# A DLRM tower on one core: first loads in another order, the last spread on three queues, and layer 1's dense part ahead of it

## The chip, the core and the metric

One core of a Trainium2 chip runs the kernel. It has TensorE (PE, matmuls, with its weight loads PEld), VectorE (DVE), ScalarE (ACT), GpSimd (POOL) and SyncE (SP); the last one only issues transfers here. ScalarE and GpSimd can issue transfers too. The metric is the device time in microseconds: the median of several runs. One more execution is taken by the profiler, and its trace gives every time below.

## The reference

2048 samples, 26 embedding tables with rows of 128 numbers, one dense vector of 128 per sample, all in fp32:

```python
e = stack([tbl_t[ids[:, t]] for t in range(26)], axis=1)
combined = concatenate([dense[:, None, :], e], axis=1)          # 27 vectors of 128
pairs = einsum('bfd,bgd->bfg', combined, combined)[:, iu0, iu1]  # 351 products
h = concatenate([dense, pairs, dense], axis=1)                   # 607 numbers
h = maximum(h @ W_top1 + b_top1, 0)      # 512
h = maximum(h @ W_top2 + b_top2, 0)      # 256
y = h @ W_top3                           # 1
```

Ten of the tables have 1000 rows; the others have 1000, 1250, 12500 or 125000.

## The kernel before

**Turns and blocks.** The batch is cut into 8 turns of 256 samples (`SPAN`), each of two blocks `b` of 128. Turn by turn the kernel brings the 27 vectors of each sample into `vecT` (a vector's 128 numbers on the partitions), multiplies each sample's vectors with each other (the gram), and runs the three layers.

**Two ways to look a row up.** Ten small tables (`LOOKUP_TABLES`) stay in the core and are looked up by matmul. ScalarE copies a turn's ids into a PSUM bank (`spread_ids`, two tables at a time, banks `psI[0]` and `psI[1]`); VectorE compares them with row numbers (`make_onehot`, 128 x 2048, three buffers); TensorE multiplies table by onehot (`look_up`), in two parts, `table_high` and `table_low`, that add up to the fp32 table. The split is made in the first turn: ScalarE writes the rounded part (`high_item`) and copies the raw table into the bank pair `psM` (`raw_to_bank`), VectorE subtracts (`low_table`). Tables 0 to 3 (`RAW`) are used raw in turn 0 and split later. The other sixteen tables are gathered by GpSimd, row by row with an indirect transfer (L291, one table and one block a time, 32 a turn), transposed by TensorE in packs of four (`transpose`), and copied by ScalarE or VectorE (`pack`).

**Gram, spread, layers.** The gram matmuls (L355) write the banks `psT` and `psG`. ScalarE and VectorE copy them to `gsb`, and nine small transfers (`spread_triple`, heights 2, 5, 8, 11, 14, 18, 20, 24 and 26 rows of 1536 bytes) lay the products of a block out on 128 partitions as `terms`, three columns; a fourth (`COLS`) holds the dense vector, loaded by `load_dense`. `high_terms` (ScalarE) and `low_terms` (VectorE) split the terms. Layer 1 (`layer1`) makes 12 matmuls for each of four chunks `c` of 128 outputs: four columns, and for each high x high, high x low and low x high. Then come `relu1`, layer 2 (`layer2`, 16 matmuls), `relu2`, layer 3 and the store of `y`. The layers of turn m run inside turn m + 1; those of the last turn run alone at the end.

**What sets the order.** Each engine has its own program, written by hand in the order in which it runs, and waits for semaphores. Nothing is scheduled by a tool. SyncE issues the first loads in the order ids of tables 0 and 1, all indices `idx` of the gathers (1 KB a partition), table 0, ids of tables 2 and 3, tables 2 to 5, and so on (L209 to L231); ScalarE issues table 1 first. GpSimd's first gather waits for `idx`. In the last turn SyncE issues the first five transfers of block 1 and ScalarE the other four (L699 to L702).

## Time and profile before

| | us |
|---|---|
| median of 3 runs | 374.34 (374.29 to 374.74) |
| the profiled execution | 373.74 |
| its span, first to last instruction | 371.9 |
| PE busy | 343.0 (92%) |
| POOL busy | 251.6 (68%) |
| DVE busy | 249.8 (67%) |
| ACT busy | 194.9 (52%) |

The span is what the trace covers; the time of an execution has 1.8 us around it. Matmuls overlap, so a busy PE tells that matmuls were queued, not that each ran at its best. Idle time of an engine that nobody waits for costs nothing, so one reads who waited for whom, and above all in the first turn and after the last, where PE isn't busy all the time.

### The profile page before, as it was taken

Reading aid. Unit: us, or ns where it says so; the run is one execution under the profiler, and the core shown is the slowest. Engines: PE = TensorE matmul, PEld = TensorE weight load, DVE = VectorE, ACT = ScalarE, POOL = GpSimd, SP = SyncE. Lnnn points to the kernel's source line nnn. Section 1 sums busy time; section 2 is a strip of 40 time slices with the busy share of each in tenths; the row PEclk is TensorE's granted clock in tenths of the full one; section 3 lists DMA queues with packets and bytes.
Section 4 is the critical chain, followed back from the end, with each engine's and each line's share of the span. In section 5 each row is a group of like instructions: output and inputs, shape, how many; then the busy total and the mean of one; then the engine's idle time right before and its main releaser. Section 6 shows DMA issues by size and latency. Waiting matters only on the chain.

```text
span 371.9 us, 10104 instructions
## 1 busy us (share of the span) xinstructions
PE 343.0 (92%) x4128; PEld 325.1 (87%) x4128; DVE 249.8 (67%) x187; ACT 194.9 (52%) x345; POOL 251.6 (68%) x268
## 2 busy tenths in 40 slices
PE   0998775999999999999999999999999999999667
PEld 0897775999899998999899999999899999999565
DVE  3799586979279664969389645978398737933210
ACT  2589855474445653474446544474447444554322
POOL 2777778877777777777777777777777777771000
PEclk9999898999999999999999999999999999999969
DMA  6995413242233513342332523342333423221000
GB/s 241 393 365 145 115 55 108 62 121 82 78 90 94 148 57 101 96 125 80 89 89 86 141 65 96 99 139 60 106 99 93 111 66 102 59 63 39 10 15 0
DMA packets 22816, 38.89 MB, mean 105 GB/s; under 512 B 6921, under 2 KB 11665, under 8 KB 22801
## 3 DMA queue, kind: packets, MB, share of 16 engines
q1 hardware_dynamic: 14316, 21.24, 18.0%
q0 software_dynamic: 8192, 16.79, 16.6%
q10 hardware_dynamic: 292, 0.67, 0.5%
q8 instruction: 8, 0.13, 0.1%
q14 instruction: 8, 0.06, 0.1%
HBM read 35.52 MB, written 0.01 MB: 96 GB/s over the span
## 4 chain that ended last, share of the span: by engine, by line
PE 74%; POOL 7%; DVE 5%; ACT 4%; DMA 4%; issue 4%; SPq 2%; DVEq 0%; POOLq 0%
PE psT L318 16%; PE psT L319 15%; PE psT L355 8%; PE psG L355 8%; PE psM L384 7%; POOL rows L291 6%; PE psM L372 4%; PE psM L373 4%; PE psM L377 4%; PE psT L334 3%; PE psG L334 3%; DMA raw_table<-tbl 3%; DVE table_low L495 2%; PE psM L392 2%; POOL w_low L274 1%
## 5 line engine op out<-in xcount | busy, mean ns | idle before, releaser
L291 POOL DMA_INDIRECT rows<-tbl,idx x256 | 244.3, 954 | 84.0 <-issue 76.4
L470 DVE TENSOR_TENSOR onehot<-psI,row_number 128x2048 fp32r<-128x2048 f32 x80 | 178.5, 2284 | 35.5 <-ACT psI L556 22.6
L318 PE MATMUL psT<-onehot,table_high 128*128 128x256 f32 x608 | 150.4, 289 | 5.2 <-DVE table_low L495 3.9
L319 PE MATMUL psT<-onehot,table_low 128*128 128x256 f32 x608 | 147.9, 285 | 0.0
L318 PEld LDWEIGHTS psT<-onehot,table_high 128*128 128x128 f32 x608 | 117.3, 193 | 8.6 <-issue 7.4
L319 PEld LDWEIGHTS psT<-onehot,table_low 128*128 128x128 f32 x608 | 117.6, 193 | 0.0
L580 ACT ACTIVATE vecT<-psT 128x256 f32<-128x256 f32 x80 | 51.5, 644 | 63.3 <-PE psT L319 63.3
L451 DVE COPY gsb<-psT 27x432 f32<-27x432 f32 x32 | 19.4, 606 | 35.2 <-PE psT L355 34.7
L372 PE MATMUL psM<-terms_high,w_high 128*128 128x256 f32 x128 | 34.1, 298 | 6.5 <-ACT terms_high L607 6.5
L355 PEld LDWEIGHTS psT<-vecT 128*64 128x64 f32 x1024 | 32.5, 142 | 7.0 <-issue 5.0
L355 PE MATMUL psT<-vecT 128*64 128x54 f32 x1024 | 34.6, 228 | 3.3 <-ACT vecT L580 2.3
L556 ACT ACTIVATE psI<-ids 128x512 f32<-128x512 int32 x40 | 26.7, 668 | 13.4 <-DMA ids<-lookup_ids 11.5
L355 PE MATMUL psG<-vecT 128*64 128x54 f32 x1024 | 33.3, 223 | 0.0
L373 PE MATMUL psM<-terms_high,w_low 128*128 128x256 f32 x128 | 33.2, 290 | 0.0
L355 PEld LDWEIGHTS psG<-vecT 128*64 128x64 f32 x1024 | 31.9, 139 | 0.1
L372 PEld LDWEIGHTS psM<-terms_high,w_high 128*128 128x128 f32 x128 | 25.4, 199 | 7.4 <-ACT terms_high L607 7.0
L384 PE MATMUL psM<-h,w2s 128*128 128x256 f32 x128 | 30.2, 380 | 0.7 <-ACT h L611 0.7
L611 ACT ACTIVATE h<-psM,b1s 128x256 f32<-128x256 f32 x32 | 15.1, 473 | 26.8 <-PE psM L377 26.8
L602 ACT ACTIVATE gsb<-psT 27x432 f32<-27x432 f32 x32 | 16.7, 521 | 23.5 <-PE psT L355 23.3
L384 PEld LDWEIGHTS psM<-h,w2s 128*128 128x128 f32 x128 | 23.2, 190 | 3.3 <-ACT h L611 0.8
L373 PEld LDWEIGHTS psM<-terms_high,w_low 128*128 128x128 f32 x128 | 25.5, 199 | 0.0
L315 PE MATMUL psT<-onehot,raw_table 128*128 128x256 f32 x64 | 15.7, 412 | 9.4 <-DVE onehot L470 9.4
(34 smaller groups left out, 286.6 us busy)
## 6 DMA issues: line engine op xcount, KB each, us to landing
ids<-lookup_ids SPq DMA_DIRECT2D x40, 256.0 KB
raw_table<-tbl SPq DMA_DIRECT2D x9, 512.0 KB, 10.5
rows<-tbl,idx POOLq DMA_INDIRECT x256
raw_w<-w_terms SPq DMA_DIRECT2D x5, 256.0 KB, 12.5
terms<-dense_t SPq DMA_DIRECT2D x8, 128.0 KB, 2.5
terms<-gsb SPq DMA_DIRECT2D x15, 39.0 KB
terms<-gsb SPq DMA_DIRECT2D x15, 36.0 KB
raw_table<-tbl ACTq DMA_DIRECT2D x1, 512.0 KB, 6.5
```

What stands on the lines that cost most here:

```text
L291: pool.indirect_dma_start(out=rows[b][:, s, :], out_offset=None, in_=table, in_offset=bass.IndirectOffsetOnAxis(ap=idx[:, 2 * turn + b, s: ...
L318: pe.matmul(o, table_high[u][:, k, :], hot, start=k == 0, stop=False)
L319: last = pe.matmul(o, table_low[u][:, k, :], hot, start=False, stop=k == BLOCKS - 1)
L334: last = pe.transpose(pack_bank(b, k)[:, s * P:(s + 1) * P], rows[b][:, k * PACK + s, :], ident[:, :])
L355: last = pe.matmul(gram_banks(r)[64 * t:64 * t + 64, h, g * 2 * VECTORS:(g + 1) * 2 * VECTORS], vecT[:, at:at + 2, :].rearrange("d s v -> ...
L372: pe.matmul(o, w1_high[:, j, w], terms_high[:, :, j, :], start=j == 0, stop=False)
L373: pe.matmul(o, w1_low[:, j, w], terms_high[:, :, j, :], start=False, stop=False)
L384: last = pe.matmul(psM[:, c % 2, 0:SPAN], w2s[:, k, c * P:(c + 1) * P], h1[:, k, :], start=k == 0, stop=k == CHUNKS1 - 1)
L451: return move(gsb[ROWS * b:ROWS * b + VECTORS, :, at:at + PAIRS].rearrange("f v (h g) -> f v h g", h=2), gram_banks(r)[ROWS * q:ROWS * q + ...
L470: dve.tensor_tensor(onehot[u % HOTS][:, :, :], psI[n][:, u % 2, :].unsqueeze(1).to_broadcast([P, BLOCKS, SPAN]), row_number[:, :].unsqueez ...
L556: act.activation(psI[q % 2][:, 0:n, :], ids[q % 2][:, 0:n, :], ACT.Copy).then_inc(ids_spread[q % 2], 1)
L580: act.activation(vecT[:, :, 1 + GATHERS + u], psT[:, u % 2, 0:SPAN], ACT.Copy)\
```

## The change

It touches the first turn and the last one.

**First turn.** `idx` is split: the part for turn 0 (L210 before, 128 bytes a partition) is SyncE's first transfer, the rest follows behind the tables, and GpSimd waits for it only in turn 1. The ids of table 0 come alone through ScalarE's queue, and are copied into a half of `psM` instead of `psI[0]`; those of table 1 come through SyncE. Table 1 moves to SyncE's queue. The tables are issued in the order 0, 1, 4, 2, 5, 3. `raw_to_bank(0)` stands ahead of ScalarE's first packs, `raw_to_bank(3)` and `low_table(3)` ahead of the packs of block 1, and `make_onehot(1, 0)` ahead of `low_table(1)`.

**Last turn.** Block 1's nine transfers are issued by three engines: heights 2, 5, 8 and 11 by GpSimd, 18 and 20 by ScalarE, 14, 24 and 26 by SyncE. Block 0's terms and the dense column of block 1 are split before the last gram copies, the three other columns when the transfers are in. Layer 1 has a bank for each chunk, so its dense column (12 matmuls) runs first, then 28 matmuls (`WARM`) whose result nobody reads, then the other 36. Layer 2's first three matmuls don't wait for the last relu. The y of turn 6 is copied in place and stored behind ScalarE's two transfers.

```diff
+WARM = 28
...
-        SP_TRIPLES = 5
+        ACT_TRIPLES, POOL_TRIPLES = [5, 6], [0, 1, 2, 3]
+        SP_TRIPLES = [t for t in range(TRIPLES) if t not in ACT_TRIPLES + POOL_TRIPLES]
...
+        def last_bank(c):
+            return psM[:, c, 0:SPAN] if c < 2 else psI[c - 2][:, 0, :]
...
-        def spread_triple(queue, b, t):
+        def spread_triple(queue, b, t, done=None):
             flat = "p j s -> p (j s)"
             queue.dma_start(terms[OFFSET[t]:OFFSET[t] + HEIGHT[t], b, 0:COLS, :].rearrange(flat),
                             gsb[ROWS * b:ROWS * b + HEIGHT[t], COLS * t:COLS * (t + 1), :].rearrange(flat))\
-                 .then_inc(spread_in[b], 16)
+                 .then_inc(spread_in[b] if done is None else done, 16)
...
-            load_ids(0, 0, True)
-            sp.dma_start(idx[:, :, :], gather_ids).then_inc(idx_in, 16)
+            sp.dma_start(idx[:, 0:2, :], gather_ids[:, 0:2, :]).then_inc(idx_in[0], 16)
             load_table(sp, 0)
+            sp.dma_start(ids[0][:, 1, :], lookup_ids[0:1, 1, :].to_broadcast([P, SPAN])).then_inc(ids_in[0], 16)
+            load_table(sp, 1)
             load_ids(0, 1, True)
-            for n in range(2, 6):
+            for n in (4, 2, 5, 3):
                 load_table(sp, n)
             load_ids(0, 2)
...
             load_table(sp, 8)
             load_table(sp, 9)
+            load_ids(0, 4)
             load_dense(0)
+            sp.dma_start(idx[:, 2:, :], gather_ids[:, 2:, :]).then_inc(idx_in[1], 16)
             for j in range(TERMS):
                 sp.dma_start(raw_w[:, j, :], w_terms[:, j, :]).then_inc(item_in[LOOKUPS + j], 16)
             sp.dma_start(raw_w[:, TERMS, :], w_terms[:, TERMS, :]).then_inc(item_in[ITEMS - 1], 16)
-            load_ids(0, 4)
...
-                spread(turn, 1, TRIPLES if more else SP_TRIPLES)
+                spread(turn, 1, range(TRIPLES) if more else SP_TRIPLES)
...
-            pool.wait_ge(idx_in, 16)
+            pool.wait_ge(idx_in[0], 16)
             for turn in range(TURNS):
                 if turn == 1:
+                    pool.wait_ge(idx_in[1], 16)
...
+            pool.wait_ge(scalar_gram, 4 * TURNS)
+            pool.wait_ge(vector_gram, 4 * TURNS)
+            for t in POOL_TRIPLES:
+                spread_triple(pool, 1, t, pool_spread_in)
...
+            pe.wait_ge(high_ready, TURNS * 2)
+            pe.wait_ge(low_ready, TURNS * 2)
+            for c in (3, 2, 1, 0):
+                if c == 0:
+                    pe.wait_ge(mlp_moved, last_turn * STEPS)
+                w = slice(c * P, (c + 1) * P)
+                pe.matmul(last_bank(c), w1_high[:, COLS, w], terms_high[:, :, COLS, :], start=True, stop=False)
+                pe.matmul(last_bank(c), w1_low[:, COLS, w], terms_high[:, :, COLS, :], start=False, stop=False)
+                pe.matmul(last_bank(c), w1_high[:, COLS, w], terms_low[:, :, COLS, :], start=False, stop=False)
+            pe.wait_ge(scalar_gram, TURNS * 4)
+            pe.wait_ge(vector_gram, TURNS * 4)
+            for n in range(WARM):
+                pe.matmul(psT[:, n % 2, 0:SPAN], table_high[0][:, n % BLOCKS, :], onehot[0][:, n % BLOCKS, :],
+                          start=True, stop=True)
+            pe.wait_ge(high_ready, TURNS * 2 + 1)
             for c in range(CHUNKS1):
-                layer1(last_turn, c)
+                w = slice(c * P, (c + 1) * P)
+                for j in range(COLS):
+                    pe.matmul(last_bank(c), w1_high[:, j, w], terms_high[:, :, j, :], start=False, stop=False)
+                    pe.matmul(last_bank(c), w1_low[:, j, w], terms_high[:, :, j, :], start=False, stop=False)
+                if c == 0:
+                    pe.wait_ge(low_ready, TURNS * 2 + 1)
+                for j in range(COLS):
+                    last = pe.matmul(last_bank(c), w1_high[:, j, w], terms_low[:, :, j, :],
+                                     start=False, stop=j == COLS - 1)
+                last.then_inc(mlp_ready, 1)
+            layer2(last_turn, 0, range(CHUNKS1 - 1))
             pe.wait_ge(mlp_moved, last_turn * STEPS + CHUNKS1)
-            for c in range(CHUNKS2):
-                layer2(last_turn, c, range(CHUNKS1))
+            layer2(last_turn, 0, [CHUNKS1 - 1])
+            layer2(last_turn, 1, range(CHUNKS1))
             layer3(last_turn)
...
-                dve.wait_ge(ids_spread[n], turn * BANK_LOADS[n] + u // 4 + 1)
+                if first and u == 0:
+                    dve.wait_ge(first_ids_spread, 1)
+                else:
+                    dve.wait_ge(ids_spread[n], turn * BANK_LOADS[n] + u // 4 + 1)
                 dve.tensor_tensor(onehot[u % HOTS][:, :, :],
-                                  psI[n][:, u % 2, :].unsqueeze(1).to_broadcast([P, BLOCKS, SPAN]),
+                                  (psM[:, 0, 0:SPAN] if first and u == 0 else psI[n][:, u % 2, :])
...
+            def low_last(first, end):
+                dve.tensor_tensor(terms_low[:, 1, first:end, :], terms[:, 1, first:end, :],
+                                  terms_high[:, 1, first:end, :].bitcast(fp32), ALU.subtract).then_inc(low_ready, 1)
...
             low_table(0)
+            make_onehot(1, 0)
             low_table(1)
-            make_onehot(1, 0)
+            low_table(2)
             gram(0, 0, True)
-            pack(0, 1, V_PACKS[1][0])
-            low_table(2)
-            for k in V_PACKS[1][1:]:
+            low_table(3)
+            for k in V_PACKS[1]:
                 pack(0, 1, k)
             make_onehot(1, 1)
             gram(0, 1, True)
-            low_table(3)
             make_onehot(1, 2)
...
+                if not more:
+                    low_terms(turn, 0)
+                    dve.wait_ge(high_ready, TURNS * 2)
+                    low_last(COLS, TERMS)
                 gram(turn, 1)
                 one_turn(turn, True)
             one_turn(TURNS - 1, False)
-            low_terms(TURNS - 1, 0)
-            low_terms(TURNS - 1, 1)
+            dve.wait_ge(high_ready, TURNS * 2 + 1)
+            low_last(0, COLS)
...
+                    act.wait_ge(onehot_ready, 1)
...
-            def relu1(m, c):
+            def high_last_dense():
+                act.activation(terms_high[:, 1, COLS, :], terms[:, 1, COLS, :], ACT.Copy).then_inc(high_ready, 1)
+            def high_last_pairs():
+                act.wait_ge(spread_in[1], TURNS * SPREAD - 16 * len(POOL_TRIPLES))
+                act.wait_ge(pool_spread_in, 16 * len(POOL_TRIPLES))
+                act.activation(terms_high[:, 1, 0:COLS, :], terms[:, 1, 0:COLS, :], ACT.Copy).then_inc(high_ready, 1)
+            def relu1(m, c, bank=None):
                 act.wait_ge(mlp_ready, m * STEPS + c + 1)
-                act.activation(h1[:, c, :], psM[:, c % 2, 0:SPAN], ACT.Relu, bias=b1s[:, c:c + 1])\
+                act.activation(h1[:, c, :], psM[:, c % 2, 0:SPAN] if bank is None else bank, ACT.Relu, bias=b1s[:, c:c + 1])\
                    .then_inc(mlp_moved, 1)
...
             act.sem_inc(y_stored, 16)
-            load_table(act, 1)
-            spread_ids(0, 0, True)
+            act.dma_start(ids[0][:, 0, :], lookup_ids[0:1, 0, :].to_broadcast([P, SPAN])).then_inc(first_ids_in, 16)
+            act.wait_ge(first_ids_in, 16)
+            act.activation(psM[:, 0, 0:SPAN], ids[0][:, 0, :], ACT.Copy).then_inc(first_ids_spread, 1)
+            act.wait_ge(ids_in[0], 16)
+            act.activation(psI[0][:, 1, :], ids[0][:, 1, :], ACT.Copy).then_inc(ids_spread[0], 1)
             spread_ids(0, 1, True)
...
+            raw_to_bank(0)
             pack(0, 0, 0)
             pack(0, 0, 1)
             move_lookup(0, MID, True)
             spread_ids(1, 1)
-            raw_to_bank(0)
             for k in range(2, PACKS):
                 pack(0, 0, k)
...
             gram(0, 0, True)
+            raw_to_bank(3)
             for k in S_PACKS[1]:
                 pack(0, 1, k)
-            raw_to_bank(3)
             spread_ids(1, 2)
             gram(0, 1, True)
...
+                if not more:
+                    high_terms(turn, 0)
+                    high_last_dense()
                 gram(turn, 1)
+                move_y(turn - 1)
+                if not more:
+                    act.wait_ge(scalar_gram, turn * 4 + 4)
+                    act.wait_ge(vector_gram, turn * 4 + 4)
+                    for t in ACT_TRIPLES:
+                        spread_triple(act, 1, t)
                 store_y(turn - 1)
-                if not more:
-                    act.wait_ge(vector_gram, turn * 4 + 4)
-                    for t in range(SP_TRIPLES, TRIPLES):
-                        spread_triple(act, 1, t)
...
             last_turn = TURNS - 1
-            high_terms(last_turn, 0)
-            high_terms(last_turn, 1)
+            high_last_pairs()
             for c in range(CHUNKS1):
-                relu1(last_turn, c)
+                relu1(last_turn, c, last_bank(c))
+            move_y(last_turn)
             store_y(last_turn)
```

SyncE's first loads, before and now (the names are the tile written and the tensor read; `raw_table4<-tbl_7` is the fifth of the ten tables):

```order
L193 DMA ids0<-lookup_ids 128x512
L210 DMA idx<-gather_ids 128x256
L176 DMA raw_table0<-tbl_0 128x1024
L193 DMA ids1<-lookup_ids 128x512
L176 DMA raw_table2<-tbl_2 128x1024
L176 DMA raw_table3<-tbl_3 128x1024
L176 DMA raw_table4<-tbl_7 128x1024
```

```order
L217 DMA idx<-gather_ids 128x32
L184 DMA raw_table0<-tbl_0 128x1024
L219 DMA ids0<-lookup_ids 128x256
L184 DMA raw_table1<-tbl_1 128x1024
L201 DMA ids1<-lookup_ids 128x512
L184 DMA raw_table4<-tbl_7 128x1024
```

The indices of turn 0 are first and an eighth as large, and table 4, the first that is split, stands two tables earlier.

VectorE from the last onehots of turn 0 to the packs of block 1, before and now:

```order
L470 TENSOR_TENSOR onehot<-psI,row_number 128x2048 x2
L495 TENSOR_TENSOR table_low<-psM,table_high 128x1024 x2
L470 TENSOR_TENSOR onehot<-psI,row_number 128x2048
L451 COPY gsb<-psT 27x27x16 x2
L451 COPY gsb<-psG 27x27x16 x2
L477 COPY vecT<-psT 128x128x4
L495 TENSOR_TENSOR table_low<-psM,table_high 128x1024
```

```order
L519 TENSOR_TENSOR onehot<-psI,row_number 128x2048 x2
L545 TENSOR_TENSOR table_low<-psM,table_high 128x1024
L519 TENSOR_TENSOR onehot<-psI,row_number 128x2048
L545 TENSOR_TENSOR table_low<-psM,table_high 128x1024 x2
L497 COPY gsb<-psT 27x27x16 x2
L497 COPY gsb<-psG 27x27x16 x2
L545 TENSOR_TENSOR table_low<-psM,table_high 128x1024
L527 COPY vecT<-psT 128x128x4 x2
```

All four subtractions are ahead of the packs now; before, the fourth (`low_table(3)`) stood behind the second gram's copies, as VectorE's last but one step of the turn.

GpSimd's end, all of it new:

```order
L190 DMA terms<-gsb 2x384 [waits vector_gram,scalar_gram]
L190 DMA terms<-gsb 5x384
L190 DMA terms<-gsb 8x384
L190 DMA terms<-gsb 11x384
```

TensorE now, between the loop over the turns and the first matmuls that need block 1's products:

```order
L465 MATMUL psM<-terms_high,w_high 128x256
L466 MATMUL psM<-terms_high,w_low 128x256
L467 MATMUL psM<-terms_low,w_high 128x256
L473 MATMUL psT<-onehot,table_high 128x256 x28
L479 MATMUL psM<-terms_high,w_high 128x256
L480 MATMUL psM<-terms_high,w_low 128x256
```

The first three rows are the last of the four chunks' dense parts; the 28 lie between them and the rest of layer 1, where nothing stood before.

## Rows read from the trace of the kernel before

**Rows 1.** Windows, one turn: us, busy and count of PE, PEld, DVE, ACT, POOL; PEclk; DMA; GB/s.
```profile
104.40:145.30 40.90, 40.90 (x517) 39.20 (x517) 29.61 (x23) 21.59 (x41) 30.84 (x34) 1.00 0.35 97
```
**Rows 2.** Timeline, first loads: start us, duration us, engine, line, operation, idle before and releaser.
```profile
6.22 0.60 ACT L556 ACTIVATE psI<-ids 128x512 f32<-128x512 int32 x1 [3.68 <-DMA ids<-lookup_ids]
...
6.92 6.69 DVE L470 TENSOR_TENSOR onehot<-psI,row_number 128x2048 fp32r<-128x2048 f32 x3 [4.72 <-ACT psI L556]
...
7.96 1.10 POOL L291 DMA_INDIRECT rows<-tbl,idx  x1 [6.57 <-DMA idx<-gather_ids]
...
16.30 1.23 DVE L495 TENSOR_TENSOR table_low<-psM,table_high 128x1024 fp32r<-128x1024 f32 x1 [2.69 <-ACT psM L572]
```
**Rows 3.** Timeline of GpSimd in turn 1: the split of the weights.
```profile
63.94 5.63 POOL L274 TENSOR_TENSOR w_low<-raw_w,w_high 128x512 fp32r<-128x512 f32 x4
```
**Rows 4.** Chain of waits at the end of turn 1: start us, duration us, what.
```profile
92.49 0.94 POOL rows L291
...
93.74 2.43 DMA rows<-tbl,idx
```
**Rows 5.** Timeline between turns 0 and 1, and at the end of turn 1.
```profile
60.22 2.28 DVE L470 TENSOR_TENSOR onehot<-psI,row_number 128x2048 fp32r<-128x2048 f32 x1
...
60.81 0.58 PE L318 MATMUL psT<-onehot,table_high 128*128 128x256 f32 x1 [3.91 <-DVE table_low L495]
...
96.30 0.65 PE L334 MATMUL psT<-ident,rows 128*128 128x128 f32 x4 [0.80 <-DMA rows<-tbl,idx]
```
**Rows 6.** Timeline of the end, with SyncE's queue (ten transfers from 336.88 on).
```profile
336.88 14.21 SPq L182 DMA_DIRECT2D terms<-gsb  x10
...
347.34 1.05 ACT L602 ACTIVATE gsb<-psT 27x432 f32<-27x432 f32 x2 [1.60 <-PE psT L355]
...
349.15 1.23 DVE L451 COPY gsb<-psG 27x432 f32<-27x432 f32 x2 [0.57 <-PE psG L355]
...
350.23 0.37 ACT L623 ACTIVATE y<-psM 1x256 f32<-1x256 f32 x1
...
355.84 0.63 ACT L607 ACTIVATE terms_high<-terms 128x512 fp32r<-128x512 f32 x1 [1.01 <-DMA terms<-gsb]
...
356.52 0.58 PE L372 MATMUL psM<-terms_high,w_high 128*128 128x256 f32 x1 [6.47 <-ACT terms_high L607]
...
365.10 3.69 PE L384 MATMUL psM<-h,w2s 128*128 128x256 f32 x16 [0.66 <-ACT h L611]
```
**Rows 7.** Transfers: tiles, queue, count, KB of each, median us from issue to landing.
```profile
terms<-dense_t SPq DMA_DIRECT2D x8, 128.0 KB, 2.5
...
idx<-gather_ids SPq DMA_DIRECT2D x1, 128.0 KB, 6.5
```
**Rows 8.** Windows of one microsecond at the start, columns as in rows 1.
```profile
2.00:3.00 1.00, 0.00 (x0) 0.00 (x0) 0.20 (x1) 0.54 (x1) 0.00 (x0) 1.00 0.22 72
...
6.00:7.00 1.00, 0.00 (x0) 0.00 (x0) 0.07 (x1) 0.60 (x1) 0.00 (x0) 1.00 1.03 409
```
**Rows 9.** Chain of waits at the end.
```profile
350.45 0.64 SPq L182
...
351.91 0.72 SPq L182
...
353.47 2.35 DMA terms<-gsb
...
357.11 0.21 PE psM L373
...
361.57 0.12 PE psM L372
```
**Rows 10.** Windows of one microsecond at the end, columns as in rows 1.
```profile
353.00:354.00 1.00, 0.00 (x0) 0.00 (x0) 0.00 (x0) 0.00 (x0) 0.00 (x0) 1.00 0.23 52
357.00:358.00 1.00, 1.00 (x7) 1.00 (x7) 0.20 (x1) 0.00 (x0) 0.00 (x0) 0.50 0.00 0
361.00:362.00 1.00, 1.00 (x10) 1.00 (x10) 0.00 (x0) 0.39 (x1) 0.00 (x0) 1.00 0.00 0
```

13 lines of the change are left out of this document (9 added, 4 removed).

## The prediction, made before the changed kernel ran

> **What bounds the kernel now.** I read the busy slices and the grouped windows first. From the second turn to the last, TensorE is busy all the time: a window of one turn, 40.9 us, has 40.90 us of matmul at full clock [rows 1]. That middle is untouched by the change, so its seven-eighths of the span stay. What is left are the two ends. At the start the timeline of the engines shows who waits for a transfer [rows 2]: GpSimd's first gather starts at 7.96, after 6.57 us of waiting for `idx`; VectorE's first onehot starts at 6.92 and its first `table_low`, behind table 4 and ScalarE's two copies of it, at 16.30. From its first gather on, GpSimd is a chain with hardly a gap: gathers at intervals of 1.25 us [rows 4], one addition, four subtractions in 5.63 us [rows 3]. It is still the last to arrive at the end of turn 1: the chain that ended last goes through the last gather of turn 1 (start 93.74, landing 2.43 us later) [rows 4], and TensorE waited 0.80 us for it and went on at 96.30 [rows 5]. So the start of the kernel is worth what GpSimd's first gather is worth, as long as TensorE gets to 96.30 early enough too. Between the two turns TensorE stood 3.91 us for VectorE's last `table_low`, until 60.81 [rows 5]. At the tail the timeline reads like a list of waits [rows 6]: TensorE is done with the turn at 350.05 (356.52 less 6.47 of standing), VectorE with its last gram copy at 350.38; no matmul until 356.52; layer 1 until 364.44 (365.10 less the wait of 0.66 for a relu); then layers 2 and 3.
>
> **The start, part by part.** Sums are against the profiled execution: span 371.9 us, its time 373.74, which is 0.60 below the median of 374.34; I carry gains over to the median unchanged.
>
> (a) GpSimd's indices. Before, `idx` (128 KB) was issued second, at 1.20, and took 6.5 us; a 128 KB transfer in the quiet middle, `terms<-dense_t`, takes 2.5 us [rows 7]. The DMA engines were not full then: 72 GB/s in the third microsecond against 409 in the seventh [rows 8]. So the first transfers are slow for another reason than bytes. Now 16 KB go first, issued at 0.74. Early end: it lands like the quiet 128 KB one, 0.74 + 2.5 = 3.24, and with the 0.2 us that the gather took to start after `idx` (1.20 + 6.5 = 7.7 against 7.96) the first gather starts at 3.5, a shift of 4.5. Late end: it lands when the first transfer of before did, whose copy by ScalarE started at 6.22 [rows 2]; first gather 6.4, shift 1.6. The ids transfer reads one row 128 times and moves 16 times the bytes, idx reads 128 different rows, like dense_t, so I stay near the early end, first gather at 4.35: shift **3.6**. It moves the whole chain of GpSimd: 64 gathers, the addition and the subtractions wait for nothing else, since the tables are split by 60 and the packs were transposed long before. The second part of `idx` is issued behind the tables; a table took 10.5 us in that queue [rows 7], so it lands by 26; GpSimd wants it at 44. Ahead of it SyncE now waits in `load_ids(0, 4)` for ScalarE's second ids copy, near 14; the dense vector, the rest of `idx` and the weights are queued behind that, and nobody wants them before 39, so it costs nothing.
>
> (b) TensorE must be able to follow. Table 4 is the third table to be issued instead of the fifth. Up to its own last byte 2.1 MB are issued (16 KB, ids of 128, 128 and 256 KB, tables 0, 1 and 4 of 512 KB) instead of 3.3 MB (ids twice 256, idx 128, five tables); 1.2 MB at 0.41 MB/us [rows 8] is 2.9 us. ScalarE, its bank copy and VectorE's first `table_low` at 16.30 [rows 2] move up by about that (ScalarE's two copies of 1 us and nothing else lie between). From there the first turn is a chain of VectorE and ScalarE (a `table_low` and a onehot, 1.23 + 2.28), so the first gram moves up by about 2.9. Then I lose half: `raw_to_bank(3)` (1.03 us) now stands on ScalarE before its packs and `low_table(3)` (1.22) on VectorE before its, so the second gram starts only about 1.3 us earlier. But `low_table(3)` is then done at about 49, and the wait of 3.91 us goes; what is late next is VectorE's `onehot(1,2)`, at 57.7 instead of 60.22. From there ten onehots at 2.2 us pace turn 1, and TensorE would come to the last pack at about 91.1. GpSimd's rows land at 96.17 - 3.6 = 92.6. So GpSimd still sets the end of turn 1, TensorE waits about 1.5 us there instead of 0.80, and the cap that TensorE puts on the shift is about 96.3 - 91.1 = 5.2. The first ids in a half of their own bring VectorE's first onehot forward by up to 2 us; that is hidden behind (a) and counts nothing. Cost if ScalarE's half queue doesn't start sooner: the first onehot stays at 6.9, VectorE is free at 13.6 [rows 2] and the chain shifts by 2.4, still inside the cap.
>
> The Trainium skill ("DMA: Bandwidth & Descriptors", Anatomy of one DMA) gives a transfer from GpSimd's queue a fixed 2.0 us plus bytes at 436 GB/s, that is 2.04 us for 16 KB. Were that to hold for SyncE's queue from the first microsecond, the gather would start at 3.0, a shift of 5.0. The quiet 128 KB transfer with its 2.5 us lies near the rule (2.3); the first ones, with 6.5, do not.
>
> **The tail, part by part.** (c) The spread of the last block. Before, SyncE issued five and ScalarE four of nine transfers; SyncE's issues start at 350.45, the third at 351.91, and the fifth starts at 353.47 and lands 2.35 later, at 355.82 [rows 9]. Now SyncE has three: the third, still at 351.91, lands at 354.3. ScalarE has two, started after its last copy and y at 350.63 (the y store goes behind them): 350.63 + 0.8 + 2.35 = 353.8. GpSimd has four small ones, and no row shows a plain transfer issued by GpSimd. Upper bound the gather, 128 rows, 1.25 us apart and 2.43 to land [rows 4]: 350.42 + 3.75 + 2.43 = 356.6. Lower bound the gap between two gathers alone, 1.25 - 0.94: 353.8, under SyncE's 354.3. The new ones have 2 to 11 rows, but the step may be mostly fixed; I take 1.0: 350.42 + 3.0 + 2.43 = **355.85**. So this edit, taken alone, brings 0.0, between -0.8 and +1.5.
>
> The Trainium skill (same page, Latency and other measured facts) puts the first byte of a GpSimd transfer at about 1 us and of the others at 0.6. That would add some 0.3 us to a landing; the rows have 2.43 against 2.35, and I use the rows.
>
> (d) ScalarE's last copy takes three of four columns: 0.63 becomes about 0.53, a gain of 0.1. The dense column and block 0 are split before the last gram copies: block 0's nine transfers start at 336.88 [rows 6], at 0.78 a step and 2.35 to land they are in at about 345.5, and ScalarE's gram copies start at 347.34 [rows 6]; 0.63 + 0.2 fit there, and VectorE's two subtractions behind them end near 347.7, with room before its copies at 349.15. Nothing lost; if the room is gone it costs up to 0.5.
>
> (e) Layer 1. Before: 48 matmuls from 356.52 to 364.44, 7.92 us. The granted clock shows why: TensorE stood from 350.05, and the clock is 1.00 in 353 to 354, 0.50 in 357 to 358, with layer 1 running, and 1.00 in 361 to 362, that is 2.4 GHz, then 1.2, then 2.4 again [rows 10]; a matmul takes 0.21 at the lower level and 0.12 at the upper [rows 9]. Now 12 of them (dense) run from 350.1, waiting for the y copy until 350.6, and end near 351.5, and 28 matmuls that nobody reads follow at 0.12, until about 354.9. So TensorE stands about 1.5 us before layer 1 instead of 6.47. In [rows 10] the clock was still 1.00 three microseconds into a standstill, so I expect 1.00. Then 36 x 0.12 + 0.16 of drain = 4.5, gain **3.4**. If the first 20 matmuls run at 0.21 as before and 16 at 0.12, it is 6.3 with the drain, gain 1.6. The 28 matmuls cost nothing while the spread lands after 354.3.
>
> (f) Layer 2 starts with three matmuls (0.23 each, 3.69 for 16 [rows 6]) while the last relu runs: the 0.66 of waiting is covered by 0.69. Gain **0.66**.
>
> Tail: 0.0 + 0.1 + 3.4 + 0.7 = **4.2**, from 3.4 (GpSimd at 1.25) to 5.7 (at 0.3). Start 3.6, from 1.6 to 4.5. Together **7.8**: 373.74 - 7.8 = 365.9 for the profiled execution, **366.5** for the median.
>
> **Rivals.** One: the first transfer is slow whatever it carries, and the shift is 1.6. For it: 72 GB/s in the third microsecond with one queue in use. Against: dense_t. 374.34 - 1.6 - 4.2 = 368.5. Two: a first transfer of 16 KB pays nothing for being first and lands like dense_t, shift 4.5, the early end of (a): 374.34 - 4.5 - 4.2 = 365.6; the slow third microsecond speaks against it, the 2.5 of [rows 7] for it. By the page's 2.04 (the Trainium skill, as above) it would be 5.0 and 365.1. Three: layer 1 runs at the lower clock all the same, 366.5 + 1.6 = 368.1; for it speaks that the last standstill ended at the lower clock and that no row shows a short burst and then a short standstill at the tail; against it that the same matmuls at 0.12 form the turns at full clock. Four, slower than before: GpSimd's plain transfers are dear. All nine must land before ScalarE's last copy, and TensorE's last matmuls wait for that. Every microsecond per issue beyond 1.0 is 3 us at the end, and once TensorE stands about as long as before, the clock costs 1.6 more. It decides from (7.8 - 1.6) / 3 = 2.1 more, 3.1 us per issue; at 4.0 the time is 374.34 - 7.8 + 9 + 1.6 = 377.1. Nothing in the trace is that dear for GpSimd (gathers 1.25 a step, subtractions 1.41), but none is a plain transfer either. Five, the change does less than it says: the sum of (b) is wrong, TensorE's path through the first two turns gains only the 1.3 us of the second gram, and the wait for `table_low` comes back as another: 374.34 - 1.3 - 4.2 = 368.8.
>
> **How the numbers follow.** Forecast 0.55, one 0.12, two 0.09, three 0.09, five 0.09, four 0.06 (half of it, 0.03, above 374). Likeliest is 366.5. The low end is both good ends, 374.34 - 4.5 - 5.7 = 364.1. The high end is both bad ends, 374.34 - 1.6 - 3.4 = 369.3, and takes rivals one, two, three and five in; rival four is left out. What a measurement can tell from no change is about 0.2%, 0.75 us. Faster by more 0.95, within 0.02, slower 0.03.
>
> **What would show each step.** First gather at 4.0 to 5.0 and not near 6.4; `table_low` first at about 13.4; no wait of TensorE for `table_low` between the turns; the last gather of turn 1 starting near 90.1 and TensorE waiting 1 to 2 us for it; turns of 40.9 us after it. In the tail the steps of GpSimd's four transfers (1.0), all landed by 355.9, granted clock 1.00 at the first matmul of layer 1, 0.12 per matmul, and no wait ahead of layer 2. The prediction is wrong if TensorE, not GpSimd, sets the end of turn 1, if GpSimd's steps are over 1.25, or if the clock is 0.50 in layer 1.

## The result, and the profile after

| | before | after |
|---|---|---|
| median beside each other | 374.54 (374.29 to 374.93, 4 runs) | 365.55 (365.49 to 367.50, 4 runs) |
| profiled execution | 373.74 | 365.55 |
| its span | 371.9 | 363.7 |
| end of VectorE's last gram copy | 350.38 | 347.82 |
| from there to the end of the span | 21.52 | 15.88 |

The ratio is 0.9763, with a 95% interval of 0.9734 to 0.9791: faster, by 9.0 us in the medians and 8.2 us in the profiled executions. The forecast was 366.5 with a range of 364.1 to 369.3, and 7.8 us of gain. The last copy of the last gram divides the span in two: what lies ahead of it is the start's gain (the middle turns are the same), and what lies behind it the tail's. **The start brought 2.56 us where 3.6 were forecast, the tail 5.64 where 4.2 were.** The sum is near because the two errors have opposite signs, so each has to be looked at alone. Executions of one kernel lie up to 3.8 us apart here (373.2 to 377.0 for the kernel before), and the granted clock of TensorE differs between them too, so the 2.56 us belong to this pair of executions; the section on start_only says how much of them goes with the clock.

First the start. The timeline of the changed kernel, its first loads; they answer to [rows 2], and the columns are the same:

```profile
3.04 1.15 POOL L302 DMA_INDIRECT rows<-tbl,idx  x1 [1.65 <-DMA idx<-gather_ids]
...
7.62 0.39 ACT L703 ACTIVATE psI<-ids 128x256 f32<-128x256 int32 x1 [2.03 <-DMA ids<-lookup_ids]
...
8.03 0.33 SPq L201 DMA_DIRECT2D ids<-lookup_ids  x1
...
13.98 1.23 DVE L545 TENSOR_TENSOR table_low<-psM,table_high 128x1024 fp32r<-128x1024 f32 x1 [1.00 <-ACT psM L631]
...
17.73 0.60 ACT L613 ACTIVATE psI<-ids 128x512 f32<-128x512 int32 x1 [3.31 <-DMA ids<-lookup_ids]
...
20.32 1.23 DVE L545 TENSOR_TENSOR table_low<-psM,table_high 128x1024 fp32r<-128x1024 f32 x1 [2.91 <-ACT psM L631]
```

The first gather starts 4.92 us earlier (7.96 to 3.04) and the first `table_low` 2.32 earlier (16.30 to 13.98). But ScalarE then stands 3.31 us for the ids of tables 4 and 5, which SyncE could only issue at 8.03, and the second `table_low` waits 2.91 us for it. In the kernel before SyncE issued the same ids at 6.84, and ScalarE copied them at 16.64 without standing for them:

```profile
6.84 0.33 SPq L193 DMA_DIRECT2D ids<-lookup_ids  x1
```

What is left of the lead at the end of turn 0 and the start of turn 1 (answering to [rows 5]):

```profile
43.84 2.08 PE L371 MATMUL psT<-vecT 128*64 128x54 f32 x64 [1.71 <-ACT vecT L639]
...
47.22 1.23 DVE L545 TENSOR_TENSOR table_low<-psM,table_high 128x1024 fp32r<-128x1024 f32 x1 [1.16 <-ACT psM L631]
48.48 1.22 DVE L497 COPY gsb<-psT 27x432 f32<-27x432 f32 x2
...
49.85 1.06 PE L350 MATMUL psT<-ident,rows 128*128 128x128 f32 x8 [2.06 <-DVE gsb L497]
...
54.56 2.08 PE L371 MATMUL psT<-vecT 128*64 128x54 f32 x64 [0.96 <-DVE vecT L527]
...
60.40 2.29 DVE L519 TENSOR_TENSOR onehot<-psI,row_number 128x2048 fp32r<-128x2048 f32 x1
...
60.93 5.63 POOL L284 TENSOR_TENSOR w_low<-raw_w,w_high 128x512 fp32r<-128x512 f32 x4 [1.85 <-ACT w_high L621]
...
63.22 0.38 PE L334 MATMUL psT<-onehot,table_high 128*128 128x256 f32 x1 [0.20 <-ACT vecT L639]
```

The wait of 3.91 us for a `table_low` is gone, as forecast. In its place TensorE waits 2.06 us for VectorE's gram copy, which stands behind `low_table(2)`. The first gram of turn 0 starts at 43.84 and the second at 54.56. In the trace of before they started at 43.10 and 52.62:

```profile
43.10 3.41 PE L355 MATMUL psT<-vecT 128*64 128x54 f32 x64 [2.25 <-ACT vecT L580]
...
52.62 2.08 PE L355 MATMUL psT<-vecT 128*64 128x54 f32 x64 [0.99 <-DVE vecT L477]
```

At the end of turn 1 there is no wait of TensorE for rows any more: its last transposes are queued without a gap. Layer 3, with which turn 1 ends, is done at 101.80, before at 104.36. Here is that layer before and now, and then GpSimd's last gather of turn 1 now:

```profile
103.34 1.02 PE L392 MATMUL psM<-h,w3s 128*1 128x256 f32 x4
```

```profile
100.78 1.02 PE L408 MATMUL psM<-h,w3s 128*1 128x256 f32 x4
```

```profile
90.69 0.94 POOL L302 DMA_INDIRECT rows<-tbl,idx  x1 [0.30 <-issue]
```

That gather starts 3.05 us earlier than before (93.74 in [rows 4]) and not 4.92 like the first one: GpSimd stood 1.85 us, until 60.93, for ScalarE's high parts of the weights, and ScalarE makes those behind its copies of the second gram, which is late.

The granted clock has a part in the 2.56 us. In the trace of before it was 0.50 from 43.5 to 46.9, in the first gram, and from 60.5 to 63.9, behind the standstill of 3.91 us; in the changed kernel it was 1.00 throughout. Two windows of before (us, busy and count of PE, PEclk, DMA, GB/s):

```profile
44.00:45.00 1.00, 1.00 (x24) 0.50 0.65 180
61.00:62.00 1.00, 1.00 (x5) 0.50 0.15 40
```

From 60.81 on, turn 1 took 43.55 us before. Less the 0.80 of waiting for rows that is 42.75, where a turn at full clock takes 40.90 [rows 1]. So about 1.8 us of what TensorE lost before there go with the lower clock (an estimate from these rows).

Now the tail, timeline and chain; they answer to [rows 6] and [rows 9]:

```profile
346.59 1.23 DVE L497 COPY gsb<-psG 27x432 f32<-27x432 f32 x2 [0.57 <-PE psG L371]
...
347.89 2.36 SPq L190 DMA_DIRECT2D terms<-gsb  x3
347.90 1.66 ACTq L190 DMA_DIRECT2D terms<-gsb  x2
348.46 2.07 POOL L190 DMA_DIRECT2D terms<-gsb  x4 [15.03 <-DVE gsb L497]
348.96 3.51 PE L473 MATMUL psT<-onehot,table_high 128*128 128x256 f32 x28
352.04 0.52 ACT L675 ACTIVATE terms_high<-terms 128x384 fp32r<-128x384 f32 x1 [4.00 <-DMA terms<-gsb]
352.62 0.38 PE L479 MATMUL psM<-terms_high,w_high 128*128 128x256 f32 x1
...
357.02 3.62 PE L400 MATMUL psM<-h,w2s 128*128 128x256 f32 x16
```

```profile
347.87 0.59 issue
348.46 1.57 POOL terms L190 x3
350.03 1.92 DMA terms<-gsb
...
353.00 0.12 PE psM L480
```

GpSimd's four transfers take 2.07 us together, the last goes out at 350.03 and lands 1.92 later. Layer 1 runs at 0.12 a matmul from its first pair on, and layer 2 follows with no wait. A window says at which clock (columns as in [rows 1]; the first window of before with layer 1 in it, 357 to 358 in [rows 10], has 0.50):

```profile
353.00:354.00 1.00, 1.00 (x10) 1.00 (x10) 0.15 (x1) 0.02 (x1) 0.00 (x0) 1.00 0.00 0
```

### The profile page after: what moved, and what is told of

Same layout as the page of the kernel before. It is cut to its first block, busy times and chain, and to the rows that moved or that the text cites. A ratio compares the mean times of both kernels' runs of the same rounds, so it can differ in the third digit from the quotient of the medians.

```text
span 363.7 us, 10170 instructions
## 1 busy us (share of the span) xinstructions
PE 342.7 (94%) x4156; PEld 323.5 (89%) x4156; DVE 250.2 (69%) x188; ACT 194.8 (54%) x347; POOL 253.6 (70%) x272
## 4 chain that ended last, share of the span: by engine, by line
PE 80%; DVE 6%; ACT 5%; DMA 5%; issue 3%; POOL 0%; SPq 0%; DVEq 0%; ACTq 0%; POOLq 0%
PE psT L334 18%; PE psT L335 17%; PE psT L371 8%; PE psG L371 8%; PE psM L400 8%; DMA ids<-lookup_ids 4%; PE psM L388 4%; PE psM L393 4%; PE psM L389 4%; PE psT L350 4%; PE psG L350 3%; DVE onehot L519 2%; PE psM L408 2%; DVE table_low L545 2%; ACT table_high L621 1%
## 5 line engine op out<-in xcount | busy, mean ns | idle before, releaser
L519 DVE TENSOR_TENSOR onehot<-psI,row_number 128x2048 fp32r<-128x2048 f32 x79 | 176.3, 2282 | 31.5 <-ACT psI L613 20.4
L335 PEld LDWEIGHTS psT<-onehot,table_low 128*128 128x128 f32 x608 | 116.4, 191 | 0.0
L371 PEld LDWEIGHTS psT<-vecT 128*64 128x64 f32 x1024 | 31.2, 138 | 6.7 <-issue 4.8
L371 PE MATMUL psT<-vecT 128*64 128x54 f32 x1024 | 33.2, 223 | 3.1 <-ACT vecT L639 1.7
L388 PE MATMUL psM<-terms_high,w_high 128*128 128x256 f32 x112 | 28.7, 288 | 0.0
L389 PE MATMUL psM<-terms_high,w_low 128*128 128x256 f32 x112 | 27.9, 282 | 0.0
L331 PE MATMUL psT<-onehot,raw_table 128*128 128x256 f32 x64 | 15.9, 411 | 8.6 <-DVE onehot L519 8.1
L497 DVE COPY gsb<-psG 27x432 f32<-27x432 f32 x32 | 19.4, 606 | 6.1 <-PE psG L371 5.6
L527 DVE COPY vecT<-psT 128x512 f32<-128x512 f32 x16 | 11.4, 714 | 17.5 <-PE psT L350 17.5
## 6 DMA issues: line engine op xcount, KB each, us to landing
raw_table<-tbl SPq DMA_DIRECT2D x10, 512.0 KB, 10.5
```

What stands on the lines that cost most here:

```text
L335: last = pe.matmul(o, table_low[u][:, k, :], hot, start=False, stop=k == BLOCKS - 1)
L371: last = pe.matmul(gram_banks(r)[64 * t:64 * t + 64, h, g * 2 * VECTORS:(g + 1) * 2 * VECTORS], vecT[:, at:at + 2, :].rearrange("d s v -> ...
L388: pe.matmul(o, w1_high[:, j, w], terms_high[:, :, j, :], start=j == 0, stop=False)
L389: pe.matmul(o, w1_low[:, j, w], terms_high[:, :, j, :], start=False, stop=False)
L497: return move(gsb[ROWS * b:ROWS * b + VECTORS, :, at:at + PAIRS].rearrange("f v (h g) -> f v h g", h=2), gram_banks(r)[ROWS * q:ROWS * q + ...
L519: dve.tensor_tensor(onehot[u % HOTS][:, :, :], (psM[:, 0, 0:SPAN] if first and u == 0 else psI[n][:, u % 2, :]) .unsqueeze(1).to_broadcast ...
```

## Experiments

They were run in three groups, each on one chip beside its own runs of the kernel before (medians 373.88, 374.13 and 374.80). The ratio is to the kernel before on the same chip; it is not exactly the ratio of the medians. The last two columns are readings of the one profiled execution: where the last gram copy ends, and what follows it. The changed kernel's own are 347.82 and 15.9.

| kernel | median, us | ratio (95%) | last copy ends | rest of span |
|---|---|---|---|---|
| start_only | 372.25 | 0.9938 (0.9909 to 0.9967) | 350.27 | 21.5 |
| tail_only | 368.61 | 0.9841 (0.9789 to 0.9893) | 350.22 | 15.9 |
| idx_only | 372.73 | 0.9947 (0.9916 to 0.9979) | 349.28 | 20.9 |
| ids_early | 363.47 | 0.9716 (0.9654 to 0.9777) | 345.61 | 15.9 |
| old_splits | 367.67 | 0.9831 (0.9810 to 0.9851) | 349.61 | 15.9 |
| warm0 | 368.57 | 0.9836 (0.9807 to 0.9864) | 348.91 | 18.4 |
| two_queues | 368.31 | 0.9843 (0.9800 to 0.9886) | 349.28 | 16.8 |
| after_again | 366.80 | 0.9783 (0.9722 to 0.9845) | 348.79 | 15.9 |
| ids_early2 | 364.43 | 0.9734 (0.9667 to 0.9800) | 346.19 | 15.8 |
| turn0_order | 363.93 | 0.9698 (0.9643 to 0.9754) | 346.06 | 15.8 |
| idx_whole | 365.45 | 0.9760 (0.9694 to 0.9826) | 347.45 | 15.9 |

### The two halves apart: start_only and tail_only

start_only is the kernel before with the new first loads, their order and the new places of the raw tables' splits. tail_only is the kernel before with the last turn of the changed one.

```diff
 start_only, against before:
+            sp.dma_start(idx[:, 0:2, :], gather_ids[:, 0:2, :]).then_inc(idx_in[0], 16)
...
-            for n in range(2, 6):
+            for n in (4, 2, 5, 3):
...
 tail_only, against before:
+        ACT_TRIPLES, POOL_TRIPLES = [5, 6], [0, 1, 2, 3]
...
+            for n in range(WARM):
...
+            layer2(last_turn, 0, range(CHUNKS1 - 1))
```

> The kernel before with the first-turn part of the change alone. Theory A (two separate parts): the last gram copy of the changed kernel ends 2.56 us earlier, so the time is 374.5 - 2.6 = 371.9. Theory B (the parts share something, the clock above all): 370 or less.

> The kernel before with the last-turn part alone. Theory A: from the last gram copy to the end 15.9 us instead of 21.5, so 374.5 - 5.6 = 368.9. Theory B: 370 or more, because part of the tail's gain hangs on the start.

Measured: the tail alone brings 5.3 us (373.88 to 368.61), with the same 15.9 us behind the last copy as in the whole change. The start alone brings 1.6 us in the medians of ten and nineteen runs, and 1.2 to 3.4 by its interval. Its own runs go from 370.2 to 374.1, and in the profiled one (373.58, among the slow of them) the last copy ends only 0.11 us earlier than before. The timeline, a line of its waits (who waited for whom: us in total, times, longest) and a window of it show what ate the lead:

```profile
49.71 2.70 PE L339 MATMUL psT<-ident,rows 128*128 128x128 f32 x12 [2.06 <-DVE gsb L456]
...
54.88 3.67 PE L360 MATMUL psT<-vecT 128*64 128x54 f32 x64 [0.96 <-DVE vecT L486]
```

```profile
POOL w_low L278 <- ACT w_high L572: 4.5, 1, 4.5
```

```profile
55.00:56.00 1.00, 1.00 (x22) 1.00 (x23) 1.00 (x1) 0.00 (x0) 0.84 (x1) 0.50 0.31 86
```

Behind the 2.06 us of standing for VectorE's copy the granted clock is 0.50 from 50.1 until 60.3, and a half of a gram takes 3.67 us instead of 2.08. So the start's gain is taken twice: by the wait, and by the clock that goes with it in this execution. GpSimd feels it too: its first gather starts 5.33 us earlier than before, but then it stands 4.5 us for ScalarE's high parts of the weights, and its last gather of turn 1 starts at 92.89, only 0.85 us earlier. The tail's gain doesn't depend on the start; the start's gain depends on how TensorE comes through turn 0.

Five profiled executions have the changed start, and two the start of before. Side by side they show how far the clock moves the start:

| profiled execution | clock 0.50 in turns 0 and 1 | turn 1 ends |
|---|---|---|
| changed kernel | nowhere | 101.80 |
| after_again | 50.0 to 53.5 | 102.37 |
| warm0 | 55.6 to 59.0 | 102.67 |
| two_queues | 51.8 to 58.6 | 102.92 |
| start_only | 50.1 to 60.3 | 104.09 |
| before | 43.5 to 46.9, 60.5 to 63.9 | 104.36 |
| tail_only (start of before) | 58.8 to 65.5 | 104.04 |

One and the same start ends turn 1 anywhere in a span of 2.3 us. With about as much time at the lower clock (two_queues against the last two) the changed start is 1.1 to 1.4 us ahead, though that time lies elsewhere in the turn. So of the 2.56 us a good part goes with the clock of these two executions. In part the change itself makes the clock better: in none of the 33 runs of the kernel before beside the experiments is the mean above 0.986, where the low stretch of its tail alone (354.1 to 360.9) makes 0.991, while 8 of 16 runs with both new ends and the 28 matmuls (after, after_again, idx_whole, two_queues) have 1.000. But start_only has the 0.991 that a start at full clock gives in only two of its ten runs. Why some keep the clock and others don't is open.

### Only GpSimd's indices: idx_only

```diff
...
+            sp.dma_start(idx[:, 0:2, :], gather_ids[:, 0:2, :]).then_inc(idx_in[0], 16)
             load_ids(0, 0, True)
-            sp.dma_start(idx[:, :, :], gather_ids).then_inc(idx_in, 16)
             load_table(sp, 0)
...
+            sp.dma_start(idx[:, 2:, :], gather_ids[:, 2:, :]).then_inc(idx_in[1], 16)
...
```

> The kernel before, with only the indices split and turn 0's 16 KB issued first. Theory C (TensorE's own path through turns 0 and 1 is the bound as soon as GpSimd moves): the first gather starts near 3.1 instead of 7.96, and the time falls only by the 0.8 us that TensorE waited for the last gather of turn 1: 373.7. Theory D (GpSimd is the bound, as predicted): 374.5 - 4.8 = 369.7.

```profile
3.72 1.10 POOL L293 DMA_INDIRECT rows<-tbl,idx  x1 [2.32 <-DMA idx<-gather_ids]
...
15.78 1.23 DVE L497 TENSOR_TENSOR table_low<-psM,table_high 128x1024 fp32r<-128x1024 f32 x1 [2.00 <-ACT psM L574]
...
60.66 0.38 PE L320 MATMUL psT<-onehot,table_high 128*128 128x256 f32 x1 [4.24 <-DVE table_low L497]
```

GpSimd's first gather starts 4.24 us earlier, and the last copy of the last gram ends 1.1 us earlier (373.88 to 372.73 in the medians; 0.8 to 3.1 us by the interval, so not the 4.8 of theory D). TensorE waits as long as before at the seam of the turns, by chance also 4.24 us, and no longer for rows at the end of turn 1. Turn 1 ends 1.20 us earlier: 0.80 is that wait for rows, 0.15 the earlier end of the wait at the seam, and 0.25 is left, which may be the clock (0.50 from 61.4 here, from 60.5 before). **So GpSimd held the kernel before by little more than the 0.80 us of [rows 5]; behind it stood TensorE's own path, and it takes the rest.** A chain of waits that goes through one engine tells who is last, not how far ahead the next one is.

### What held TensorE's path in turn 0: ids_early

```diff
...
-            for n in (4, 2, 5, 3):
-                load_table(sp, n)
+            load_table(sp, 4)
+            load_table(sp, 2)
             load_ids(0, 2)
+            load_table(sp, 5)
+            load_table(sp, 3)
...
```

> The changed kernel, with the ids of tables 4 and 5 issued ahead of tables 5 and 3 instead of behind them. Theory E (in the changed kernel ScalarE stands in order behind these ids, which land at 17.7, and with it VectorE's second low_table at 20.3): low_table starts near 17.5, the path of TensorE moves up by 2.2 or more until GpSimd's last gather of turn 1 is the bound again; time 365.5 - 2.2 = 363.3. Theory F (the chain is held by the gram copies behind low_table(2) instead): 365.5, within 0.5.

Its timeline, ScalarE and VectorE:

```profile
14.92 0.69 ACT L615 ACTIVATE psI<-ids 128x512 f32<-128x512 int32 x1
...
18.00 1.23 DVE L547 TENSOR_TENSOR table_low<-psM,table_high 128x1024 fp32r<-128x1024 f32 x1 [0.38 <-ACT psM L633]
```

ScalarE no longer stands for the ids, the second `table_low` is 2.32 us earlier than in the changed kernel, the second gram starts at 52.51 instead of 54.56, and turn 1 ends at 99.60 instead of 101.80. The median is 363.47 where 363.3 was expected. The granted clock was below 1.00 from 47.8 to 51.2 in this execution and not at all in the changed kernel's, so the gain isn't the clock's. GpSimd doesn't stand for the weights' high parts any more either, and its last gather of turn 1 starts at 88.64 instead of 90.69. To have the two beside each other on one chip they were run again:

> The changed kernel with the ids of tables 4 and 5 asked for before raw table 5 in place of after raw table 3 (order 4, 2, ids, 5, 3), beside the changed kernel on one chip. If the stand of ScalarE for these ids is what took part of the start's gain, it is 2 us below the changed kernel (363.5), in every execution at full clock. If it was only the clock that differed, the two agree within 0.5 us.

> The changed kernel once more, beside the three below on one chip. Expected 365.5, with turn 1 ending at 101.8 and the last copy of the last gram at 347.8 in an execution at full clock.

364.43 against 366.80, 2.4 us where 2 were expected; the last copies end at 346.19 and 348.79. Both profiled executions had the lower clock for about as long (47.3 to 50.8 and 50.0 to 53.5). Both kernels ran somewhat slower than the first time, and by about as much. That the place of the ids of tables 4 and 5 costs the start 2 us is shown twice.

### The places of the raw tables' splits: old_splits

The changed kernel with `raw_to_bank(0)` and `(3)`, `low_table(2)` and `(3)` and `make_onehot(1, 0)` where they were.

```diff
...
+            low_table(1)
             make_onehot(1, 0)
-            low_table(1)
+            gram(0, 0, True)
+            pack(0, 1, V_PACKS[1][0])
             low_table(2)
-            gram(0, 0, True)
-            low_table(3)
-            for k in V_PACKS[1]:
+            for k in V_PACKS[1][1:]:
                 pack(0, 1, k)
             make_onehot(1, 1)
             gram(0, 1, True)
+            low_table(3)
             make_onehot(1, 2)
...
```

> The changed kernel, with raw_to_bank(0), raw_to_bank(3), low_table(2), low_table(3) and make_onehot(1, 0) back where they stood before. Theory G (the moved splits are what gave the start its gain, since they take the 3.9 us wait for low_table(3) away): the wait comes back and the time is 365.5 + 2.5 = 368.0 or more. Theory H (moving low_table(2) ahead of the gram copies cost as much as it gave): 365.5, within 0.5.

```profile
53.33 2.08 PE L371 MATMUL psT<-vecT 128*64 128x54 f32 x64 [1.16 <-DVE vecT L527]
...
60.69 0.57 PE L334 MATMUL psT<-onehot,table_high 128*128 128x256 f32 x1 [3.31 <-DVE table_low L545]
```

The second gram is 1.2 us earlier than in the changed kernel, which is the price of the new places, and the wait at the seam is back with 3.31 us, which is what they save (the clock was lower with it, from 60.6 to 64.1). The last copy ends at 349.61 instead of 347.82, 1.8 us later; the medians are 0.9 and 2.1 us above the two of the changed kernel. Against after_again, which had the lower clock for as long, turn 1 ends 1.0 us later (103.38 and 102.37). Both halves of term (b) about the splits are borne out: something is lost ahead of the second gram, and more is won at the seam. What they save on balance is 1 to 2 us, less than the 2.5 of theory G.

### Both halves together, and GpSimd's cap: turn0_order

ids_early, and in addition VectorE moves the first gram before it splits table 2, and ScalarE does the bank copy of table 3 and the weights' high parts in the 3.8 us in which it stood ahead of its ids copy at 56.56.

```diff
 VectorE, against ids_early:
             low_table(1)
-            low_table(2)
             gram(0, 0, True)
-            low_table(3)
+            low_table(2)
             for k in V_PACKS[1]:
                 pack(0, 1, k)
+            low_table(3)
             make_onehot(1, 1)
...
 ScalarE:
             gram(0, 0, True)
-            raw_to_bank(3)
             for k in S_PACKS[1]:
                 pack(0, 1, k)
+            raw_to_bank(3)
+            for n in range(LOOKUPS, ITEMS):
+                high_item(n)
             spread_ids(1, 2)
             gram(0, 1, True)
-            for n in range(LOOKUPS, ITEMS):
-                high_item(n)
```

> As before, and in addition at the end of turn 0: VectorE moves the first gram before it splits raw table 2, and splits raw table 3 behind its packs (in place of both ahead of them); ScalarE copies raw table 3 to the bank behind its packs and makes the weights' high parts in the time in which it stands before the ids of tables 4 and 5 of turn 1. Theory TensorE alone: its wait of 2.06 us for VectorE's gram copy shrinks by about 1.2, and its short waits for ScalarE at the start of turn 1 go, so that turn 1 ends 1.5 us earlier than with the early ids alone (98.1) and the time is 362.0. Theory GpSimd's cap: the last gather of turn 1 lands at about 91.3 whatever TensorE does, TensorE waits there for rows again for 1 to 1.5 us, and turn 1 ends at 99.3, the time at 363.2, as with the early ids alone.

Its timeline, and its chain of waits at the end of turn 1:

```profile
50.29 3.48 PE L373 MATMUL psT<-vecT 128*64 128x54 f32 x64 [0.96 <-DVE vecT L529]
...
91.88 0.65 PE L352 MATMUL psT<-ident,rows 128*128 128x128 f32 x4 [1.49 <-DMA rows<-tbl,idx]
```

```profile
89.17 2.59 DMA rows<-tbl,idx
```

TensorE's second gram starts at 50.29, 2.2 us before that of ids_early, and nothing of it is left behind 91.88: TensorE waits 1.49 us for the last gather, as the cap says, and turn 1 ends at 99.95 (99.60 in ids_early, 99.80 in ids_early2, where TensorE already waited 0.53 us for these rows). The median is 363.93, 0.5 below ids_early beside it and 0.7 above the 363.2 of the cap; 362.0 would have been TensorE's path alone. **This is the state that the prediction described for the changed kernel: GpSimd last, TensorE waiting 1.5 us at the last pack.** It took two more edits to reach it. It is the best of the versions together with ids_early (2.5% to 3.6% below before by its interval); the 0.5 us between it and ids_early2 are inside the spread of their runs. Its own four runs lie within 0.64 us (363.61 to 364.25), those of ids_early2 beside it within 3.2. What TensorE loses to the clock in turns 0 and 1 may now be covered by the wait for GpSimd, but that isn't shown: its runs also had the better clocks (0.995 to 1.000, against 0.986 in the slowest of ids_early2), and no run here varied the clock alone.

### Size or place of the first transfer: idx_whole

```diff
-            sp.dma_start(idx[:, 0:2, :], gather_ids[:, 0:2, :]).then_inc(idx_in[0], 16)
+            sp.dma_start(idx[:, :, :], gather_ids).then_inc(idx_in[0], 16)
...
-            sp.dma_start(idx[:, 2:, :], gather_ids[:, 2:, :]).then_inc(idx_in[1], 16)
...
```

> The changed kernel with the first transfer of gather indices undivided (128 KB in place of 16, still first in SyncE's queue; the rest behind the dense part falls away). Theory size: the indices land by their bytes, near 4.2 as the first ids of the same size class do after issue, the first gather starts at 4.5 in place of 3.0 and the rest shifts no more than GpSimd's slack. Theory place alone: a first transfer lands in 2.0 us whatever its size up to 128 KB, and the first gather stays at 3.0. In both TensorE's path decides the start of turn 1, so that the time stays at 365.5 to 366.0; only if GpSimd decides is it 367.

Groups of DMA issues, first of idx_whole, then of the changed kernel (tiles, queue, count, KB of each, median us to landing), and the gather of idx_whole:

```profile
idx<-gather_ids SPq DMA_DIRECT2D x1, 128.0 KB, 2.2
```

```profile
ids<-lookup_ids ACTq DMA_DIRECT2D x1, 128.0 KB, 4.4
...
idx<-gather_ids SPq DMA_DIRECT2D x1, 16.0 KB, 2.0
```

```profile
3.26 1.15 POOL L300 DMA_INDIRECT rows<-tbl,idx  x1 [1.87 <-DMA idx<-gather_ids]
```

All 128 KB land in 2.2 us when they are first, 16 KB in 2.0; behind the 256 KB of ids they took 6.5 [rows 7]. So with these neighbours the size hardly matters; the gather starts 0.22 later than with 16 KB, and the time (365.45) is not above the changed kernel's. The split of `idx` wasn't needed. What matters is what goes out ahead of it and beside it. The slow one is the ids' transfer, which reads one row 128 times: 4.4 us for 128 KB, first in ScalarE's own queue. The neighbours may count too: in idx_only the same 16 KB, first in SyncE's queue, took 2.7 us, with a table of 512 KB going out from ScalarE beside them, as in the kernel before. Whether `idx` was slow before because it stood behind the ids in the same queue, or because of what was in flight together with it, these runs don't tell apart.

### The 28 matmuls that nobody reads: warm0

```diff
-WARM = 28
+WARM = 0
```

The 28 matmuls are left out.

> The changed kernel without the 28 matmuls that nobody reads. Theory I (they keep the clock at its upper level): TensorE stands from about 349 to 352.6 instead of 0.1 us; part of layer 1's 36 matmuls runs at 0.21 instead of 0.12, up to 20 of them: between 0 and 1.8 us longer, 366.5 taken. Theory J (not needed after so short a standstill): 365.5.

Its timeline and two of its windows:

```profile
353.80 0.55 PE L479 MATMUL psM<-terms_high,w_high 128*128 128x256 f32 x1 [3.59 <-ACT terms_high L675]
```

```profile
353.00:354.00 1.00, 0.20 (x1) 0.23 (x2) 0.31 (x1) 0.52 (x1) 0.00 (x0) 0.50 0.00 0
357.00:358.00 1.00, 1.00 (x7) 1.00 (x7) 0.00 (x0) 0.00 (x0) 0.00 (x0) 0.50 0.00 0
```

Without them TensorE stands 3.59 us after the dense part, and the clock is 0.50 when layer 1 begins and still in 357 to 358. The tail is 18.39 us long instead of 15.88: the 28 matmuls are worth 2.5 us and cost nothing, and they are most of term (e). 366.5 was expected, 368.57 came. The profiled execution is 3.6 us above the changed kernel's; 2.5 of that is the tail, and 1.1 the start, where this execution also had the lower clock from 55.6 to 59.0.

### The third queue: two_queues

```diff
-        ACT_TRIPLES, POOL_TRIPLES = [5, 6], [0, 1, 2, 3]
+        ACT_TRIPLES, POOL_TRIPLES = [5, 6, 7, 8], []
...
```

> The changed kernel with the last spread on two queues again, five transfers from SyncE and four from ScalarE (without the y store ahead of them). SyncE's fifth starts 2.9 us after its first and lands 2.35 later: 347.9 + 3.0 + 2.35 = 353.3 instead of 351.95, so if the three queues are worth anything 365.5 + 1.3 = 366.8; if the DMA engines and not the issues set the landing: 365.5.

```profile
349.37 3.25 ACTq L190 DMA_DIRECT2D terms<-gsb  x4
...
354.41 0.52 ACT L670 ACTIVATE terms_high<-terms 128x384 fp32r<-128x384 f32 x1 [4.91 <-DMA terms<-gsb]
```

ScalarE's last copy starts 5.13 us after the last gram copy (349.28) instead of 4.22, and the tail is 0.94 longer. So GpSimd's queue is worth 0.9 us, where the prediction gave it nothing; the rest of the 1.5 to 2.8 us by which the median lies above the changed kernel's two goes with a later start, in the profiled execution one at the lower clock from 51.8 to 58.6.

## Why the prediction came out near, and where it failed

**(a) The shift of GpSimd: too small at its first gather, too large at its last.** First gather at 4.35 forecast, 3.04 measured, a shift of 4.92 instead of 3.6. It lies above the early end of the range, 4.5, because 16 KB land in 2.0 us and not in 2.5. The error was to leave room for "the first transfers are slow": the slow one was the transfer behind the ids, as idx_whole shows. The second error is the sentence that the whole chain moves with it, "wait for nothing else". The split of the weights waits for ScalarE, which makes the high parts behind the second gram, and of the 4.92 us 3.05 are left at the last gather of turn 1 (90.69, near the forecast 90.1 by two errors that cancel). GpSimd's chain and TensorE's are not two separate paths. The rule of the Trainium skill that the prediction weighed ("DMA: Bandwidth & Descriptors", Anatomy of one DMA: 2.0 us plus bytes at 436 GB/s, there for GpSimd's queue) gives 2.04 and 2.3 for SyncE's 16 and 128 KB; the rows of the changed kernel and of idx_whole have 2.0 and 2.2. It agrees with these two and not with others: the 16 KB of idx_only took 2.7, the 128 KB of ids 4.4. Rival two's price by it (365.1) would have been right about the gather, though not about what the gather is worth.

**(b) TensorE can follow with a cap of 5.2: this is the step that failed.** "So the first gram moves up by about 2.9" was worked out from VectorE's first `table_low`, which did move up by 2.32. The first gram moved back by 0.74. The chain of VectorE and ScalarE in turn 0 has a second input, the ids of tables 4 and 5, and the change pushes them back: table 1's ids come later in a half of their own (ScalarE copies them at 7.62, before at 6.22), SyncE waits for that copy in `load_ids(0, 2)` and issues at 8.03 (before at 6.84), and behind tables 4, 2, 5 and 3 they land at 17.7, 1.1 later than ScalarE copied them before (16.64). I counted the bytes ahead of table 4, and for `load_ids(0, 4)` named the wait and what is queued behind it, but not for `load_ids(0, 2)`. The same term forecast that the second gram starts 1.3 earlier; it started 1.9 later. And `onehot(1, 2)` came at 60.40 instead of 57.7. TensorE came to its last pack of turn 1 at about 93.9 and not at 91.1 (95.5 before); how the prediction gets from 57.7 to 91.1 it doesn't say, ten onehots at 2.2 us end at 79.7. The sign "the prediction is wrong if TensorE, not GpSimd, sets the end of turn 1" came true: no wait for rows, turn 1 ends 2.56 earlier. Half of rival five was what happened (TensorE's path gains less than the shift), only with 2.56 instead of 1.3, since the wait for `table_low` didn't come back as another of its size. The ledger of the 2.56 has a term that the prediction lacks, the clock: 2.1 us lost up to the end of the second gram, 3.9 won at the seam, 0.8 won at the rows, and about 1.8 because TensorE ran at full clock behind the seam; against that stand 1.9 us by which turn 1 of the changed kernel is longer than a middle turn (42.79 us from the end of the second gram, against 40.90). With the ids asked for earlier the same path gains 4.8 (turn 1 ends at 99.60), near the cap as forecast but with the clock in it again, and in turn0_order GpSimd is last again. The ids explain 2.3 us of what the first gram lacks (43.84 to 41.53 in ids_early). That is 1.57 earlier than before and not 2.9, and the rest stays open.

**(c) The spread: over-priced.** Landing at 355.85 forecast, in the time of before; measured 351.95, which is 354.51 there (2.56 later). The step between GpSimd's transfers was 0.52 instead of 1.0 (2.07 for four), the landing 1.92 instead of 2.43, and 0.59 of standing before the first was not in the sum. By the start of ScalarE's copy behind the last gram copy (4.22 us now, 5.46 before) the gain is 1.24 us instead of 0.0, inside the range. The error is the row it was taken from: an indirect gather of 128 rows is far from a plain transfer of 2 to 11. The Trainium skill ("DMA: Bandwidth & Descriptors", Latency and other measured facts) gives about 1 us to the first byte of a GpSimd transfer and 0.6 to the others, 0.4 apart and not the 0.3 that the prediction made of it. The landings don't show it, 1.92 against 2.05 for SyncE's last in two_queues; the 0.59 ahead of the first may hold it.

**(d)** 0.63 became 0.52 us: right. The early splits of block 0 and the dense column lie at 343.1 to 344.6, ahead of VectorE's copies at 344.79, and cost nothing.

**(e) and (f) Layer 1 and the seam to layer 2: right.** From its first matmul to layer 2, 8.58 us before (7.92 and the wait of 0.66) and 4.40 after: a gain of 4.18 where 3.4 + 0.66 = 4.06 were forecast, with the clock at 1.00 as forecast. warm0 shows the mechanism. The price of the lower clock was too small: rivals three and four take 1.6 us, where (e)'s own two gains are 1.8 apart (3.4 and 1.6), and warm0 measured 2.5.

**The sum.** Start 2.56 against 3.6, tail 5.64 against 4.2: 8.2 against 7.8. Both errors are inside the ranges given for them, and they cancel; that is luck. Luck is in the clock too: it stayed at 1.00 in three of the changed kernel's first four runs, and in one of four in after_again. The forecast for the whole was near; the statement who sets the end of turn 1 was not. ("A table took 10.5 us" is no line of [rows 7]; the profile of before has 10.5 as the median of SyncE's nine tables.)

## What to carry to other kernels

When a wait for one engine is taken away, work out the second path with all its inputs before counting the gain: here a transfer was issued earlier by putting others later, and one of those (256 KB of ids behind a semaphore wait and four tables) fed the path that was next. Of a reordered queue, list for every transfer when it may be issued and what is ahead of it, not only for those that were moved up. Work that nobody reads, on an engine that stands anyway, can pay for itself by keeping the clock (2.5 us here), and it is cheap to try with and without. And before a gain of a microsecond or two is put down to an edit, compare the granted clock of the two executions window by window.

## What the runs showed of the hardware

- SyncE's first transfer landed in 2.0 us (16 KB) or 2.2 us (128 KB), and in 2.7 us (16 KB) where ScalarE sent for a table of 512 KB beside it (idx_only). One that reads one row 128 times took 4.4 us for 128 KB, and the 128 KB behind such a one of 256 KB in the queue took 6.5.
- GpSimd issued plain transfers of 2 to 11 rows every 0.52 us. SyncE took 2.36 us for three of 14 to 26 rows, 0.79 each, and ScalarE 1.66 for two of 18 and 20, 0.83 each; before, SyncE's first two, of 2 and 5 rows, took 1.46 together (350.45 to 351.91 [rows 9]), 0.73 each. GpSimd's first started 0.59 us after the copy that it waited for.
- The lower clock of TensorE in turns 0 and 1 differs from execution to execution, and in three kernels the spread goes with it. Mean granted clock and time: the changed kernel 1.000 and 365.5 three times, 0.991 and 367.5 once; idx_whole 1.000 and 365.1 to 365.6, 0.991 and 368.0; ids_early 0.995 and 363.3 to 363.5, 0.986 and 366.3. In the kernel before it doesn't: at a mean of 0.982 its times go from 373.2 to 377.5, and start_only has 370.2 and 372.2 at 0.991. So two executions of one kernel can't be compared to a microsecond without the clock, and the mean clock alone isn't enough. What decides in which standstill the clock falls wasn't tried.
